# Gated cross-attention and routed experts: four expert weight splits moved into the last attention step, attention values weighed tile by tile

**Profiler page.** The page is one execution under the profiler, slowest core; times in us unless marked ns, Lnnn a source line. Parts: engine busy times, 40 slices in busy tenths (PEclk is TensorE's granted clock), DMA queues, the critical chain, the costliest instruction groups (busy, mean ns, idle before and its releaser), DMA issues. The chain is left out here.

```text
span 854.9 us, 16055 instructions
## 1 busy us (share of the span) xinstructions
PE 761.9 (89%) x4853; PEld 597.0 (70%) x4853; DVE 587.2 (69%) x1245; ACT 410.2 (48%) x834; POOL 489.4 (57%) x698
## 2 busy tenths in 40 slices
PE   1565898999999999999999999999775999999996
PEld 1343676777777777777777777777563787887885
DVE  7883576877877877877877867866268556565652
ACT  4335455656666666666567567543154122222221
POOL 1536787788788788788788888860042112322310
PEclk9877799999999999999999999988877899999999
DMA  6722733443343443443443443330073001101100
GB/s 191 200 73 50 152 80 70 94 104 74 90 105 71 93 103 69 97 97 71 101 91 73 106 86 76 81 79 13 6 259 127 13 26 38 50 19 45 51 25 25
DMA packets 149816, 69.96 MB, mean 82 GB/s; under 512 B 133678, under 2 KB 137774, under 8 KB 149776
## 3 DMA queue, kind: packets, MB, share of 16 engines
q1 hardware_dynamic: 147376, 62.11, 31.4%
q0 software_dynamic: 2400, 7.34, 2.5%
HBM read 29.82 MB, written 8.68 MB: 45 GB/s over the span
## 5 line engine op out<-in xcount | busy, mean ns | idle before, releaser
L608 DVE TENSOR_REDUCE peak<-top 112x24 f32<-112x384 f32 x256 | 130.4, 551 | 85.8 <-PE top L1152 85.7
L1183 PEld LDWEIGHTS pv_acc<-v,p 128*112 128x112 f32 (+1 forms) x1536 | 156.9, 179 | 18.9 <-issue 12.8
L1183 PE MATMUL pv_acc<-v,p 128*112 128x66 f32 (+2 forms) x1536 | 163.3, 264 | 5.4 <-DVE ctx_parts L625 3.1
L857 ACT ACTIVATE p<-score 128x448 f32<-128x448 f32 x192 | 96.9, 539 | 54.6 <-PE score L1169 50.9
L1489 POOL DMA_INDIRECT out<-x_tile,index x15 | 16.0, 1064 | 132.1 <-DVE x_tile L1570 132.1
L1709 PE MATMUL hidden<-up_split,xt_hi 128*128 (+1 forms) x240 | 79.5, 414 | 6.0 <-DVE down_split L1512 4.3
L1152 PE MATMUL top<-kT,qT 128*112 128x384 f16 x256 | 70.4, 349 | 9.1 <-DMA kT<-stack_k 6.0
L1725 PE MATMUL result<-down_split,h_hi 128*128 (+1 forms) x240 | 76.6, 400 | 1.1 <-DVE h_lo L1563 1.1
L1009 POOL TENSOR_TENSOR stack_k<-t_ka,stack_k 128x512 f16<-128x512 f32 (+1 forms) x48 | 55.9, 1164 | 36.0 <-ACT stack_k L826 36.0
L994 POOL TENSOR_TENSOR t_ka<-t_kb,t_r 128x512 f32<-128x512 f32 x64 | 67.2, 1049 | 5.0
L998 POOL TENSOR_TENSOR t_ka<-t_ka,row_kn_w 128x512 f32<-128x512 f32 (+1 forms) x48 | 66.4, 1383 | 3.8
(11 more groups left out here) (236 smaller groups left out, 1774.3 us busy)
## 6 DMA issues: line engine op xcount, KB each, us to landing
y_raw<-in_ctxT SPq DMA_DIRECT2D x16, 375.0 KB, 3.9
x_raw<-in_x SPq DMA_DIRECT2D x16, 224.0 KB, 3.3
x_scratch<-x SPq DMA_DIRECT2D x16, 224.0 KB, 3.3
w_raw<-in_W0aT SPq DMA_DIRECT2D x3, 512.0 KB, 6.8
w_more<-in_W0bT SPq DMA_DIRECT2D x3, 512.0 KB, 6.2
vd_scratch<-vd SPq DMA_DIRECT2D x1, 1056.0 KB, 5.0
v<-vd_scratch SPq DMA_DIRECT2D x16, 66.0 KB, 2.1
w_raw<-in_Wq SPq DMA_DIRECT2D x1, 1024.0 KB, 7.8
```

Of the source, the lines that this page charges most:

```text
L608: nv.tensor_reduce(peak[:, g % 2, 0:W // SEG, h], top[h % 2][0:T, 0:W].rearrange("t (s k) -> t s k", k=SEG), AX.X, ALU.max)\
L857: ns.activation(p[g % 2][k][:, :], score[(3 * g + k) % 2][:, 0:G * T], ACT.Exp, scale=SCALE).then_inc(s["exp_ready"], 1)
L1183: last = nt.matmul(pv[0:T, h * VW:h * VW + width], p[g % 2][k][0:USED[k], cols], v[st.parity][0:USED[k], G * g + h, :], start=k == 2, stop ...
```

**Old kernel.**

- median of three runs: 857.16 us
- profiled execution: 856.61 us, span 854.9 us
- TensorE products busy: 761.9 us (89%)
- VectorE busy: 587.2 us (69%)
- ScalarE busy: 410.2 us (48%)
- GpSimd busy: 489.4 us (57%)
- TensorE busy from 664.4 to 850.4 us: 183.58 of 186.00 us, granted clock 0.99
- TensorE busy from 621.2 to 664.4 us: 27.04 of 43.20 us, granted clock 0.74

**Computes.**

```python
q = _ln(_layernorm(x) @ Wq + bq); k = _ln(y_main @ Wk + bk); v = y_main @ Wv + bv      # by head
ctx = _attn(q, k, v) + _attn(q, k_dca, v_dca)
x = x + tanh(g_xattn) * (ctx @ Wo + bo)
z = _layernorm(x)
top_expert = argmax(softmax(z @ Wg.T))                       # two experts
out0 = gelu(z @ W0a.T + b0a) @ W0b.T + b0b                   # W0a: 1024 x 512, W0b: 512 x 1024
out1 = relu(z @ W1a.T + b1a) @ W1b.T + b1b
x = x + tanh(g_ffn) * where(top_expert == 0, out0, out1)
```

**Patch.** The split tile of the up weights is now allocated over the projection weights of attention, which are not read any more in the last attention step. Chunks 0 to 3 (the up weights of expert 0) are split there, and chunks 3 to 6 are loaded there, as the three raw buffers come free. The keep-awake products read `wo` instead of `wq`. The routing constants are written by GpSimd at the end of the attention block. In the second block the ranking products stand before the bias rows, the second tile waits for 12 chunks and the third for all 16, and the last four chunks are split after the first tile's hidden rows. In every attention step the key tiles are taken in the order 2, 0, 1, and `weigh` has the key tile as its outer loop, with one wait for each tile. A tile of the opening shares memory with another.

```diff
+KEY_ORDER = [2, 0, 1]
+SPLIT_EARLY = 4
+LOADED_EARLY = 7
@@ build
+        with ExitStack() as over_projections:
+            ups = over_projections.enter_context(nc.sbuf_tensor("up_split", [P, 2, 2, KC * F], F32R))
@@ attend: sync
+                    if b == B - 1:
+                        for n in range(RAWS, LOADED_EARLY):
+                            sp.wait_ge(first_lo, n - RAWS + 1)
+                            load_raw(sp, a, n, raw, first_in)
                     body(st)
@@ attend: vector
+                def first_low(n):
+                    dve.wait_ge(first_hi, n + 1)
+                    nv.tensor_tensor(ups[:, 0, 1, n * F:(n + 1) * F], raw[n % RAWS][:, :],
+                                     ups[:, 0, 0, n * F:(n + 1) * F], ALU.subtract).then_inc(first_lo, 1)
...
                     if st.c:
                         shifts(st.b, 3)
+                        if is_step(st, B - 1):
+                            first_low(0)
                         context(st.b, 1)
+                        if is_step(st, B - 1):
+                            first_low(1)
+                            first_low(2)
...
                         context(st.b, 2)
+                        if is_step(st, B - 1):
+                            first_low(3)
@@ attend: scalar
-                    for k in tiles:
-                        n = b * (3 * NG) + (3 * g + k)
+                    for turn in tiles:
+                        n = b * (3 * NG) + (3 * g + turn)
                         act.wait_ge(s["score_ready"], n + 1)
-                        ns.activation(p[g % 2][k][:, :], score[(3 * g + k) % 2][:, 0:G * T],
+                        ns.activation(p[g % 2][KEY_ORDER[turn]][:, :], score[(3 * g + turn) % 2][:, 0:G * T],
                                       ACT.Exp, scale=SCALE).then_inc(s["exp_ready"], 1)
...
+                def first_high(n):
+
+                    act.wait_ge(first_in[n % RAWS], 16 * (n // RAWS + 1))
+                    ns.activation(ups[:, 0, 0, n * F:(n + 1) * F], raw[n % RAWS][:, :], ACT.Copy)\
+                        .then_inc(first_hi, 1)
...
                         shift_rows(st, "mt1", 1)
+                    if is_step(st, B - 1):
+                        act.wait_ge(s["score_ready"], st.b * (3 * NG) + 1)
+                        first_high(0)
+                        first_high(1)
...
                         guess(m, "K0")
+                    if is_step(st, B - 1):
+                        first_high(2)
                     if st.c:
                         shift_rows(st, "mt3", 3)
+                    if is_step(st, B - 1):
+                        first_high(3)
@@ attend: tensor
                 def weigh(st, g):
 
-                    pe.wait_ge(s["exp_ready"], st.b * (3 * NG) + 3 * (g + 1))
                     at_least(pe, s["ctx_free"], st.b * NG + g)
                     if g == 0:
                         pe.wait_ge(vd_in[st.parity], transfers(st.b, st.parity, 1))
-                    for h in range(G):
-                        cols = slice(h * T, (h + 1) * T)
-                        for k, v, width in ((2, v_last, VW), (0, v_first, HD + 1), (1, v_mid, HD + 1)):
-                            last = nt.matmul(pv[0:T, h * VW:h * VW + width], p[g % 2][k][0:USED[k], cols],
-                                             v[st.parity][0:USED[k], G * g + h, :], start=k == 2, stop=k == 1)
+                    for turn, (k, v, width) in enumerate(((2, v_last, VW), (0, v_first, HD + 1), (1, v_mid, HD + 1))):
+                        pe.wait_ge(s["exp_ready"], st.b * (3 * NG) + (3 * g + turn + 1))
+                        for h in range(G):
+                            last = nt.matmul(pv[0:T, h * VW:h * VW + width], p[g % 2][k][0:USED[k], one(h, T)],
+                                             v[st.parity][0:USED[k], G * g + h, :], start=turn == 0 and h == 0, stop=turn == 2,
+                                             skip_group_check=True)
                     last.then_inc(s["pv_ready"], 1)
@@ experts: vector (numbers of chunks)
-                split(0)
-                dve.wait_ge(s["consts"], 8)
+                dve.wait_ge(route_consts, 8)
...
-                split(1)
-                split(2)
+                split(4)
                 dve.wait_ge(s["ranked"], 1)
...
-                for n in range(3, 5):
+                for n in range(5, 7):
                     split(n)
...
-                split(5)
                 low_tokens(0)
-                for n in range(6, 8):
-                    split(n)
+                split(7)
...
-                        for n in range(8, 11):
+                        for n in range(8, 10):
                             split(n)
...
-                        split(11)
+                        split(10)
...
                     if t == 0:
-                        for n in range(12, 16):
-                            split(n)
+                        split(11)
                     if t:
                         finish(t - 1)
                     for j in range(2):
                         low_hidden(t, j)
+                    if t == 0:
+                        for n in range(12, 16):
+                            split(n)
@@ experts: scalar
-                    if t == 0:
-                        for n in range(12, 16):
-                            high_weights(n)
                     high_hidden(t, 0)
                     high_hidden(t, 1)
+                    if t == 0:
+                        for n in range(12, 16):
+                            high_weights(n)
@@ experts: tensor
-                    if t == 1:
-                        split_done(len(CHUNKS))
+                    if t in (1, 2):
+                        split_done((12, len(CHUNKS))[t - 1])
```

More of the change, by code:

```diff
@@ L198, in build @@
         mask, before = sbuf("mask", [T, B]), sbuf("mask_before", [T, B + 1])
+        routing = (sbuf("tri", [T, T]), sbuf("ones", [T, P]), sbuf("place", [T, P]), sbuf("steps", [P, TILES + 1]),
+                   sbuf("back", [T, B]), sbuf("ids", [T, B]))
+        route_consts = sem("route_consts")
         ring = sbuf("w_raw", [P, RAWS * F])
@@ L212, in build @@
             attend(nc, a, w, rows, norms, kdT, vd_dram, gates, identf, identh, x1_dram, ring, raw, first_in,
-                   late, mask, before)
-        experts(nc, a, gates, late, identf, x1_dram, raw, first_in, mask, before, out)
+                   late, mask, before, routing, route_consts, ups, first_hi, first_lo)
+        experts(nc, a, gates, late, identf, x1_dram, raw, first_in, mask, before, routing, route_consts, ups, out)
 CHUNKS = [(e, kind, k) for e in range(2) for kind in ("up", "down") for k in range(4)]
@@ L226, in load_raw @@
     dst = raw[n % RAWS][:, :] if kind == "up" else raw[n % RAWS][:, :].rearrange("p (j n) -> p j n", j=2)
-    eng.dma_start(dst, src).then_inc(w_in[n], 16)
+    eng.dma_start(dst, src).then_inc(w_in[n % RAWS], 16)
 def attend(nc, a, w, rows, norms, kdT, vd_dram, gates, identf, identh, x1_dram, ring, raw, first_in, late, mask,
-           before):
+           before, routing, route_consts, ups, first_hi, first_lo):
     with ExitStack() as ctx:
@@ L297, in attend @@
             yd = tb("yd", [P, KK, B, DCA])
-            kbd, sqd, knd = tb("d_kb", [P, C]), tb("d_sq", [P, C]), tb("d_kn", [P, C])
+            kbd, sqd = tb("d_kb", [P, C]), tb("d_sq", [P, C])
+            knd = sqd
             stackd = tb("stack_d", [P, H, P], F16)
@@ L1095, in _ @@
                 run_steps(pool, body, chain, opening, between)
+                tri, ones, where, steps, back, ids = routing
+                ng.iota(where[:, :], [[1, P]], base=0, channel_multiplier=0,
+                        allow_small_or_imprecise_dtypes=True).then_inc(route_consts, 1)
+                ng.iota(steps[:, :], [[P, TILES + 1]], base=0, channel_multiplier=0,
+                        allow_small_or_imprecise_dtypes=True).then_inc(route_consts, 1)
+                ng.iota(back[:, :], [[-T, B]], base=SLOTS - 1, channel_multiplier=-1,
+                        allow_small_or_imprecise_dtypes=True).then_inc(route_consts, 1)
+                ng.iota(ids[:, :], [[T, B]], base=-ABSENT, channel_multiplier=1,
+                        allow_small_or_imprecise_dtypes=True).then_inc(route_consts, 1)
+                ng.memset(ones[:, :], 1.0).then_inc(route_consts, 1)
+                ng.memset(tri[:, :], 1.0).then_inc(route_consts, 1)
+                pool.wait_ge(route_consts, 6)
+                ng.affine_select(out=tri[:, :], in_=tri[:, :], compare_op=ALU.is_gt, fill=0.0, base=0,
+                                 pattern=[[1, T]], channel_multiplier=-1).then_inc(route_consts, 2)
             @block.tensor
@@ L1163, in scores @@
                 def scores(st, g, tiles):
-                    for k in tiles:
-                        n = st.b * (3 * NG) + (3 * g + k)
+                    for turn in tiles:
+                        n, k = st.b * (3 * NG) + (3 * g + turn), KEY_ORDER[turn]
```

(49 more changed lines are left out.)

11 lines of the change are left out of this document (4 added, 7 removed).

**Predicted.** The prediction took VectorE's weight splits to hold the second tile's start, after which TensorE runs without pause. An 8 us earlier start less 2 to 3 us left 5.7, attention even: 857.2 - 5.7 = 851.5 us, range 844 to 858.

**Effect.** Run time went down by 0.77%.

| | before | after |
|---|---|---|
| median of seven runs | 857.22 us (856.15 to 862.37) | 852.52 us (851.92 to 854.01) |
| ratio, 95% interval | | 0.9923 (0.9900 to 0.9946) |
| profiled execution | 856.61 us, span 854.9 us | 854.01 us, span 852.3 us |
| TensorE products busy | 761.9 us | 762.0 us |
| VectorE busy | 587.2 us | 585.0 us |

The kernel became faster by 4.7 us or 0.5% by the medians; the estimate from all the runs is 0.8%, with an interval from 0.5 to 1.0%. The work of the engines is the same; what changed is when TensorE waits. The two profiles are apart by only 2.6 us: the profiled execution of after was the slowest of its seven, and that of before, 856.61 us, was faster than six of the seven timed ones.

The account below looks back on a forecast made before the run.

Parts of the forecast that it names:

- What bounds the end: Second block, from 664.40 us: TensorE runs through the experts' tiles without pause, so earlier second-tile up products end the kernel earlier.
- The main cause: Second block: VectorE's weight splits held the second tile; four move into attention, the last four behind the first tile's hidden rows.
- The index 3.3 us earlier: Routing: ranking products no longer queue behind the bias rows, so the index comes at about 629.7 us instead of 632.96.
- The second tile's start 8 us earlier: Second block: with six splits gone from in front, the second tile's products start near 656 us instead of 664.40.
- Two to three us given back: Third tile's turn: it waits for the late splits, now ahead of its statistics, giving back 2 to 3 us.
- Attention even: Attention: finer waits win back at most 4.7 us and cost up to 9 us if nothing hides them; taken as even.
- The 4.7 us of waits behind the exponentials: Attention: weight loads sat 4.7 us behind the exponentials, the most that finer waits could win back.
- the strongest way to the other side: Attention and second tile: added waits cost fully, none of 4.7 us returns, colder TensorE takes 3 us, giving 862 us.
- The 128 added waits: Attention: two added waits in each of 64 groups, costing up to 9 us if nothing hides them.
- The early splits fit into idle time, with 0.2 us of delay: Last attention step: four of the sixteen splits fit gaps of ScalarE and VectorE, with 0.2 us of delay.

**Why the prediction came out right, and which steps of it missed.**

I predicted 851.5 us; the kernel took 852.52, from 857.22. The sum held, some of its terms did not, and part of the agreement is luck: a missing gain at the index (3.3 us) was made good in part by a larger gain behind it and by a smaller loss at the third tile. Net, the block gave 4.1 us in the profiles, where I had 5.7.

1. **What bounds the end.** TensorE runs without a pause once the second expert tile has its up products going, so starting that tile earlier ends the kernel earlier. Right: from the first tile's close to the last one's it is 171.2 us before and after, and in every variant.

2. **The main cause.** The gain comes with the new order of the work in the second block, and the splits that left it bring none by themselves. Of the changed kernel, putting back the last four weight splits ahead of the first tile's hidden rows closed the first tile 3.4 us later (56.0 instead of 52.6 us after the block's start) and took the kernel to 858.89 us, no faster than before. Putting the bias rows back ahead of the ranking products closed it 2.6 us later, and the kernel took 855.86 us. With both put back, and the value products as before (one wait for all three exponentials of a group), only the four early splits and the early constants were left, and the kernel took 861.44 us, 0.24% slower than before, with the first tile closed 6.2 us later, at 58.8 us. Before, it was closed at 56.7 and 58.8 us in two profiles. Part of the 58.8 is a later index (13.5 us after the block's start against 11.8 in both of those); less these 1.7 us the mark is near 57 us by estimate, still no gain. So the four splits in the last attention step bring nothing by themselves: without the new orders VectorE's queue still holds the second tile, TensorE waiting 5.88 us for its last split. Nor is the order shown to pay by itself: with the late splits alone, on the kernel before, the third tile's turn came 9.6 us after the second tile's start instead of 7.2, with TensorE waiting 2.83 us for its rows, and the first tile was closed at 59.1 us. With the early splits and the late ones together it was closed at 55.2 us, and with the ranking in front as well at 52.6; what is shown is the worth of each order inside the changed kernel.

3. **The index 3.3 us earlier.** This step failed: it came 11.7 us after the block's start, as before. I took the 3.64 us that the ranking products had needed before. Started first, 3.1 us earlier after the block's start than before, they took 7.01 us at a granted clock of 0.50, 1.2 GHz. TensorE had had no product for 4.3 us before the block, and the clock stayed at 0.50 through all of these narrow products. Before, the four bias rows ran ahead of them; the clock rose during these, to a mean of 0.76 over the routing. Even so the new order is the better one: with the bias rows in front the ranking shrank to 4.53 us but began 4.2 us later. By how much it is better varies: with the bias rows in front the index came between 11.8 and 13.5 us after the block's start in five profiles, with the ranking in front at 11.7 in all four. The Trainium skill, "TensorE: Matmul & The Clock Gate", section "What's actually happening", says that an idle array runs at half rate by default and that the length of the ramp differs from run to run. The trace agrees: the clock was at 0.50 as the block began, and the bias rows took 5.3 us in the kernel before and 6.7 us in the kernel with the late splits alone, whose routing code is the same.

4. **The second tile's start 8 us earlier.** Mis-sized because of step 3: it came 5.7 us earlier (37.5 instead of 43.2 us after the block's start). The reason was right, fewer and later splits in front of it; without any gain at the index it gave more than the 4.7 us that are left of the 8.

5. **Two to three us given back.** The mechanism was right, the size a little too large: the late splits stand before the third tile's statistics, and its turn waits. The trace shows a mark 5.7 us earlier at the second tile's start and 4.1 us earlier at the first tile's close, 1.6 us given back. TensorE's idle time there is only 0.81 us, because its up products ran at half clock for longer than before. But the third tile's turn comes 8.8 us after the second tile's start in all four profiles that have the early and the late splits, with 0.47 to 1.47 us of idle time, and 7.2 us after it before: VectorE's queue sets that distance, whatever the clock.

6. **Attention even.** Right in the steady steps, 32.25 us each in every kernel, but for neither of the reasons I weighed. The 4.7 us of waits behind the exponentials disappeared, while the waits for the normalization (`ctx_parts`) grew from 2.8 to 9.4 us; neither sets the length of a step. In a step TensorE's products are busy 31.7 of 32.2 us before and 31.9 of 32.3 us after, and its weight loads 24.8 us in both, so it is not the weight loads that limit it, as the strongest way to the other side had it. The 128 added waits cost nothing visible: on the kernel before, the finer waits alone left 13 steps at 418.7 us and had a ratio of 0.9991 (0.9969 to 1.0013). That way to the other side was also added up wrongly: its own terms (9 us for the waits and 3 us for the clock, on top of 851.5) give 863.5 us and not 862.

7. **The early splits fit into idle time, with 0.2 us of delay.** Mis-sized: one group of value products waited 1.35 us for the normalization behind a split of 1.22 us. The stretch around it, from the 14th stored batch to the second block, moves by much more. Without splits in attention it took 45.0 to 47.8 us in three kernels, at a granted clock of 0.85 to 0.90. With them it took 46.0 to 47.4 us in three profiles, at a similar clock, and 50.5 to 51.0 us in three others, at 0.78 or 0.79. Both kernels that have the early splits and the old value products are among the latter. So the early splits may cost up to 5 us where the clock falls; whether they bring that about is not shown.

The profiled pair is apart by 2.6 us only: the block gained 4.1 us, the last attention steps 1.8 us, and what lies ahead of them lost 3.3 us, nearly all of it in the opening. The opening's loss is no effect of the change that can be seen: the changed kernel with the old value products stored its first batch 0.2 us earlier than before, and two kernels with the opening of before stored it 4.6 and 4.9 us later.

What stays open is what the finer waits do beside the early splits. Taking them out of the changed kernel made it 0.3 to 0.4% slower (855.54 us beside 852.68 us), of which the trace shows 0.9 us as a wait: the last group of value products waited for the third exponential. The rest lies in the last attention steps, at a lower granted clock; whether that clock is chance wasn't settled. Nor is it shown that the late splits would have won their 3.4 us on the kernel before; alone they gave a ratio of 0.9979 (0.9956 to 1.0003).

**What to carry to other kernels.**

When a queue of preparatory work stands ahead of the first tiles, first ask which of it the next tile needs and put the rest behind; here moving a quarter of the work elsewhere gave nothing until that was done. When products are moved to the head of a stage, cost them at the clock of an engine that has just been idle, not at the time they took behind other work. A wait ahead of an instruction is a gain only if that instruction's engine limits the step: here 4.7 us of such waits vanished, others grew, and the step, in which the products were busy 98% of the time, kept its length.

**What the runs showed that I had not expected.**

The 32 ranking products, narrow ones of 15 columns, took 7.0 us at half clock in all four profiles of kernels that begin with them, against 3.64 to 4.53 us after the bias rows. The difference is more than any single copy or split on that path.

The granted clock moves a fixed piece of code by microseconds from one execution to the next: the block of the kernel before closed its first tile after 56.7 us in one profile and 58.8 us in another, and in the kernel after, whose routing ran at half clock in both of its profiles, the mark came at 52.6 and 52.5 us. The kernel before ran from 853.42 to 861.05 us over thirty runs; terms of 1 to 2 us could be told apart only by marks inside the block and not by the time. In the nine profiles two stretches were fixed, the 13 steps from the first stored batch to the 14th (418.7 to 418.8 us) and the block from its first closed tile to its last (171.2 us). All the rest of the spread lay in the opening, where the first batch was stored between 154.6 and 159.6 us, in the last attention steps (45.0 to 51.0 us), and ahead of the first closed tile (52.5 to 59.1 us).
